# Corner weights and products in PSUM, a shared bank, reordered convolutions and split end copies in a four-stage convolution kernel

**Trace summary.** One profiled execution on the slowest core, in us unless ns is written; L12 is line 12 of the kernel. 1 busy time (PEld: TensorE's weight loads), 2 busy tenths in 40 slices (PEclk: granted clock), 3 DMA queues, 4 the chain that ended last, 5 costly groups with the idle time before them and its releaser, 6 DMA issues.

```text
span 4533.0 us, 74261 instructions
## 1 busy us (share of the span) xinstructions
PE 4221.4 (93%) x24997; PEld 2019.7 (45%) x24997; DVE 2922.9 (64%) x5468; ACT 1808.1 (40%) x1991; POOL 3256.4 (72%) x3094
## 2 busy tenths in 40 slices
PE   2799999999999999999999999999999999999992
PEld 2344444444444444444444444444444444444440
DVE  4556667666766666666667766766676666667552
ACT  1334344334443444444344444443444444444431
POOL 1777777777777777777777777777777777777750
PEclk9899999999999999999999999999999999999995
DMA  3677787877778787777868877787777878778752
GB/s 101 205 226 236 225 247 219 243 227 235 238 233 241 227 251 239 234 241 225 245 218 246 247 229 241 222 247 234 236 239 233 241 226 241 241 230 249 235 184 63
DMA packets 479569, 1024.32 MB, mean 226 GB/s; under 512 B 261924, under 2 KB 298116, under 8 KB 474628
## 3 DMA queue, kind: packets, MB, share of 16 engines
q1 hardware_dynamic: 325636, 516.15, 39.3%
q10 hardware_dynamic: 55296, 302.01, 19.6%
q0 software_dynamic: 98304, 201.52, 15.7%
HBM read 864.66 MB, written 73.99 MB: 207 GB/s over the span
## 4 chain that ended last, share of the span: by engine, by line
PE 68%; DMA 8%; DVE 8%; SPq 5%; POOL 5%; issue 5%; ACT 1%; ACTq 0%; DVEq 0%; POOLq 0%
PE ps_r L1454 48%; POOL ring L600 5%; PE ps_y L1466 5%; PE ps_c L1440 5%; DMA taps_c<-plane_act 4%; PE ps_a L1393 3%; SPq L414 3%; DMA wino<-xn_a 2%; PE ps_t L1480 2%; DMA plane_act<-act_c 2%; DVE ring L1177 1%; DVE col_hat L1166 1%; PE ps_a L1440 1%; PE ps_y L1487 1%; SPq L420 1%
## 5 line engine op out<-in xcount | busy, mean ns | idle before, releaser
L600 POOL DMA_INDIRECT ring<-patch_table,idx_part x3072 | 3248.2, 1057 | 1126.2 <-issue 1114.0
L1454 PE MATMUL ps_r<-select,image 128*128 128x512 f32 x6912 | 3170.2, 604 | 54.4 <-ACT image L661 49.3
L1454 PEld LDWEIGHTS ps_r<-select,image 128*128 128x128 f32 x6912 | 1262.5, 191 | 1452.8 <-issue 1432.8
L1166 DVE TENSOR_TENSOR col_hat<-ps_r,col_hat 128x512 f32<-128x512 f32 x1152 | 794.4, 690 | 1381.1 <-PE ps_r L1454 1339.8
L650 ACT ACTIVATE select<-row_in,minus_row 128x1536 f32<-128x1536 f32 x384 | 605.0, 1575 | 788.3 <-PE ps_r L1454 730.1
L652 ACT ACTIVATE select<-select,one_col 128x1536 f32<-128x1536 f32 x384 | 605.4, 1577 | 12.5
L1177 DVE TENSOR_TENSOR ring<-ring,w_cur 128x768 f32<-128x768 f32 x512 | 486.4, 950 | 20.1 <-DMA ring<-patch_table,idx_part 20.1
L669 ACT COPY samples<-ps_t 128x512 f32<-128x512 f32 x256 | 149.8, 585 | 849.8 <-PE ps_t L1480 849.8
L1466 PEld LDWEIGHTS ps_y<-col_hat,w_dense 128*32 128x32 f32 x9216 | 229.0, 110 | 298.0 <-issue 297.9
L1466 PE MATMUL ps_y<-col_hat,w_dense 128*32 128x128 f32 x9216 | 332.2, 277 | 0.0
L1181 DVE TENSOR_TENSOR ring<-ring 128x384 f32<-128x384 f32 x512 | 282.3, 551 | 4.4
(11 more groups left out here) (230 smaller groups left out, 2300.9 us busy)
## 6 DMA issues: line engine op xcount, KB each, us to landing
row_in<-coord_table ACTq DMA_DIRECT2D x384, 768.0 KB
col_hat<-coord_table SPq DMA_DIRECT2D x384, 768.0 KB
ring<-patch_table,idx_part POOLq DMA_INDIRECT x3072
taps_c<-plane_act SPq DMA_DIRECT2D x144, 268.1 KB
taps_c<-xn_c SPq DMA_DIRECT2D x192, 130.0 KB
coord_table<-wino SPq DMA_DIRECT2D x64, 216.0 KB
wino<-xn_a SPq DMA_DIRECT2D x96, 130.0 KB
plane_act<-act_c SPq DMA_DIRECT2D x192, 65.0 KB
```

What stands on the lines that cost most here:

```text
L600: nc.gpsimd.indirect_dma_start(out=ring[j][:, h % 2, k, :], out_offset=None, in_=table, in_offset=bass.IndirectOffsetOnAxis(ap=idx_part[:, ...
L1166: v.tensor_tensor(hat_t, ps_r[:, (s + t) % 2], hat_t, ALU.mult).then_inc(tile_weighed, 1)
L1454: ins = mm(ps_r[:, (s + t) % 2], image[:, m, t], select[s % 2][:, m], start=(m == 0), stop=(m == PAIRS - 1))
```

**Old kernel.**

| | before |
|---|---|
| median of 3 runs | 4552.56 us (4544.15 to 4554.67) |
| profiled execution, its own time | 4534.8 us |
| span of the profiled execution | 4533.0 us |
| TensorE matmul busy | 4221.4 us (93%) |
| VectorE busy | 2922.9 us (64%) |
| ScalarE busy | 1808.1 us (40%) |
| GpSimd busy | 3256.4 us (72%) |
| mean granted TensorE clock | 0.974 of full speed |

**Computes.**

```python
def _gn(v, G=32, eps=1e-05):              # with 32 channels: mean and variance of every channel plane
    ...
# stage S/A: x + Winograd 3x3 convolution of gn(x) (6x6 tiles in, 4x4 out, weights given in the 36 frequencies)
x = x + _L0_conv_ref(_gn(x), L0_conv_weight, L0_conv_bias)

# deformable 3x3 convolution, 8 groups of 4 channels
def _L1_conv_ref(x, offset_w, offset_b, prelu_a, dconv_w, dconv_b):
    offset = _prelu(_conv2d(x, offset_w, offset_b), prelu_a)     # 18 channels: dy, dx of 9 taps
    return _deform_conv(x, offset, dconv_w, dconv_b)
    # py = h + ky + dy; px = w + kx + dx; y0 = floor(py); x0 = floor(px)
    # corners = [(y0, x0, (y0+1-py)*(x0+1-px)), (y0, x0+1, (y0+1-py)*(px-x0)),
    #            (y0+1, x0, (py-y0)*(x0+1-px)), (y0+1, x0+1, (py-y0)*(px-x0))]
    # sampled = sum over the corners of x[corner] * weight * valid; y = einsum('bgikhw,goik->bgohw', sampled, w) + b
x = x + _L1_conv_ref(_gn(x), ...)

# four binary 3x3 convolutions with batch norm and a 1x1 shortcut, rounded after each
def _L2_conv_ref(x, conv_w, ds_w, bn_gamma, bn_beta, bn_mean, bn_var):
    ...
    out01 = qhtanh(out01) + qhtanh(identity0)
    x_b1l0 = qrelu(qhtanh(out01) + qhtanh(op1))
    out10 = bconv(x_b1l0, 2)
    ...
    return qrelu(qhtanh(op3) + qhtanh(out11))
x = x + _L2_conv_ref(_gn(x), ...)

# 3x3 convolution and an edge branch, weighed by channel attention
def _L3_conv_ref(x, W_conv, b_conv, W_edge, W_att1, b_att1, W_att2, b_att2):
    edge_out = jnp.einsum('oc,bchw->bohw', W_edge, jnp.abs(diff_v))     # diff_v: row above less row below
    combined = THETA * conv_out + (1.0 - THETA) * edge_out
    h = jax.nn.relu(combined.mean(axis=(2, 3)) @ W_att1.T + b_att1)
    attn = jax.nn.sigmoid(h @ W_att2.T + b_att2)
    return combined * attn[:, :, None, None]
x = x + _L3_conv_ref(_gn(x), ...)
```

**Patch.** Six things are changed together.

1. The PSUM tensor `ps_t` (one bank) becomes the second bank of `ps_c`; TensorE waits for ScalarE's last read of that bank before a turn (`LAST_READ`), and for the copy of a turn before it writes a second half of a stage C convolution (`second_bank`).
2. The freed bank is `ps_w`. Once a part, VectorE copies the 96 corner weights per partition of that part into it (`take_weights`). `weigh_corners` becomes two multiplications of 384 elements, the lower corners' into `ps_w`, the upper corners' in place; `add_rows` adds the lower products from `ps_w`.
3. ScalarE does the absolute value and the 1 - |x| of the columns' coordinates, on VectorE before; the sign of `w_dense` goes with it.
4. In a third of a slot TensorE takes stage A ahead of stage C, the offset convolution moves from third (14, 1) to (14, 2), and both halves of the edge convolution run before the wait for `edges`.
5. ScalarE places two of the three parts of `image` in the last slot of the period before.
6. In the fill, the late weights are loaded in slot 0, the table is cleared after them, and VectorE's `prepare_rest` runs before the last slot of period -1 instead of after it. For the first image's stage A and the last image's stage C the tap copies are shared by SyncE's and ScalarE's queues, and the last image's `act_c` is copied straight to the taps instead of by way of `plane_act` in DRAM.

```diff
@@ -75,15 +75,17 @@
 S_DVE = ["moments0", "spread0", "norm0"]
 S_PE = ["mean0", "var0"]
 S_ACT = ["std0"]
-A_DVE = ["freqs", "inverse", "x1", "moments1", "spread1", "norm1", "offsets_read", "index", "selectors", "hats", "weights"]
+A_DVE = ["freqs", "inverse", "x1", "moments1", "spread1", "norm1", "offsets_read", "index", "selectors", "columns", "weights"]
 A_PE = ([f"freq{a}" for a in range(FREQ)] + ["mean1", "var1", "offconva", "offconvb", "offsets"]
         + [f"patch{j}" for j in range(NPATCH)] + ["coords"])
 A_ACT = ([f"freq{a}" for a in range(FREQ)] + ["conv", "std1", "offconva", "offconvb"]
-         + [f"patch{j}" for j in range(NPATCH)] + ["coords"])
+         + [f"patch{j}" for j in range(NPATCH)] + ["coords", "hats"])
 C_DVE = ["moments2", "spread2", "norm2", "relu0", "down", "relu1", "relu2", "x3", "moments3", "spread3", "norm3", "edges",
          "out"]
 C_PE = ["mean2", "var2", "conv0a", "conv0b", "downa", "downb", "conv1a", "conv1b", "conv2a", "conv2b", "conv3a",
         "conv3b", "mean3", "var3", "edgea", "edgeb", "squeeze", "excite"]
+
+LAST_READ = {8: "downb", 11: "conv1b", 14: "conv2b", 17: "conv3b", 23: "excite"}
 C_ACT = ["std2", "conv0a", "conv0b", "downa", "downb", "conv1a", "conv1b", "conv2a", "conv2b", "conv3a", "conv3b",
          "std3", "edgea", "edgeb", "squeeze", "excite"]
 
@@ -267,10 +269,13 @@
         attn = sb("attn", [P, 1])
 
         ps_a = psum("ps_a", [P, 2, HALF])
-        ps_t = psum("ps_t", [P, HALF])
         ps_y = psum("ps_y", [P, P])
+
+        ps_w = psum("ps_w", [P, HALF])
         ps_r = psum("ps_r", [P, 2, HALF])
         ps_c = psum("ps_c", [P, 2, HALF])
+
+        ps_t = ps_c[:, 1]
 
 
         w_freq_in = sem("w_freq_in")
@@ -343,6 +348,9 @@
         coords_t = v_flat.rearrange("p (r s) -> p r s", s=P)[0:DSEL]
         image_next = t_flat[:, 0:PAIRS * WIN * C]
 
+        lower = ps_w[:, 0:GTAPS * 2 * C].rearrange("p (k f) -> p k f", f=2 * C)
+        w_part = ps_w[:, GTAPS * 2 * C:GTAPS * 2 * C + JB * GTAPS * CORNERS].rearrange("p (j k m) -> p j k m", j=JB, k=GTAPS)
+
         zeros = values[:, 0, 0, 0:4].rearrange("p k c -> p (k c)")
 
         def strip_rows(t):
@@ -385,6 +393,21 @@
         prep_small = raw_part(32)
         dense_mask = raw_part(8)
 
+        def copies(dst, src, ks):
+
+
+            for k in ks:
+                dx, s = divmod(k, STRIPS)
+                lo = 1 + XW + s * RS * XW if s > 0 else dx
+                hi = 1 + XW + (s + 1) * RS * XW if s < STRIPS - 1 else dx + XG
+                yield dst[dx * C:(dx + 1) * C, lo - dx:hi - dx], src[s * C:(s + 1) * C, lo - s * RS * XW:hi - s * RS * XW]
+
+        def first_image(n):
+            return known_zero(n)
+
+        def last_image(n):
+            return isinstance(n, int) and n == N - 1
+
         n_weight_dmas = 0
         block = ctx.enter_context(nc.Block())
 
@@ -405,14 +428,10 @@
                 sp.dma_start(t[C:P, 0, 0:W], t[0:P - C, RS, 0:W]).then_inc(done, 16)
                 sp.dma_start(t[0:P - C, RS + 1, 0:W], t[C:P, 1, 0:W]).then_inc(done, 16)
 
-            def copy_taps(dst, src, done):
-
-                for dx in range(SHIFTS):
-                    for s in range(STRIPS):
-                        lo = 1 + XW + s * RS * XW if s > 0 else dx
-                        hi = 1 + XW + (s + 1) * RS * XW if s < STRIPS - 1 else dx + XG
-                        sp.dma_start(dst[dx * C:(dx + 1) * C, lo - dx:hi - dx],
-                                     src[s * C:(s + 1) * C, lo - s * RS * XW:hi - s * RS * XW]).then_inc(done, 16)
+            def copy_taps(dst, src, done, shared):
+
+                for to, frm in copies(dst, src, range(0, SHIFTS * STRIPS, 2 if shared else 1)):
+                    sp.dma_start(to, frm).then_inc(done, 16)
 
             def store_plane(dst, src, done):
 
@@ -435,8 +454,6 @@
             sp.dma_start(slope[:], prelu_a.to_broadcast([P, 1])).then_inc(vec_in, 16)
 
             sp.wait_ge(zeroed, 4)
-            sp.dma_start(table.rearrange("(p q) f -> p q f", p=P),
-                         zeros[:, None, :].to_broadcast([P, 2 * BLOCKS, PATCH])).then_inc(table_cleared, 16)
             for lo in (0, 1 + XW + STRIPS * RS * XW):
                 sp.dma_start(plane_act.ap()[:, lo:lo + 1 + XW], act_c[0:C, 0:1 + XW]).then_inc(planes_cleared, 16)
 
@@ -492,21 +509,23 @@
                     halo(rows_a, halo_a)
 
             def a(n, s):
-                if s == 2 and known_zero(n):
+                if s == 0 and known_zero(n):
                     load_later()
+                    sp.dma_start(table.rearrange("(p q) f -> p q f", p=P),
+                                 zeros[:, None, :].to_broadcast([P, 2 * BLOCKS, PATCH])).then_inc(table_cleared, 16)
                 if s == 10:
                     sp.wait_ge(a_dve.sem, a_dve.at(n, "x1"))
 
                     load_x((n + 1) % N)
                 if s == 12:
                     sp.wait_ge(a_dve.sem, a_dve.at(n, "norm1"))
-                    copy_taps(taps_a, xn_a, taps_a_in)
+                    copy_taps(taps_a, xn_a, taps_a_in, first_image(n))
                 if s in (17, 18):
                     if s == 17 and known_zero(n):
                         sp.wait_ge(table_cleared, 16)
                     store_patches(n, s - 17)
                 if s == 21:
-                    sp.wait_ge(a_dve.sem, a_dve.at(n, "hats"))
+                    sp.wait_ge(a_act.sem, a_act.at(n, "hats"))
                     to = coord_table[bass.ds((n % 2) * ITEMS, ITEMS), :].rearrange("i (r j p) -> j i r p", r=ROWS, j=JB)
                     for j in range(JB):
                         sp.dma_start(to[j], coords_t[j * ITEMS:(j + 1) * ITEMS]).then_inc(coords_out, 16)
@@ -517,8 +536,8 @@
             def c(n, s):
                 if s == 3:
                     sp.wait_ge(c_dve.sem, c_dve.at(n, "norm2"))
-                    copy_taps(taps_c[:], xn_c, taps_c_in)
-                if s in (7, 10, 13):
+                    copy_taps(taps_c[:], xn_c, taps_c_in, last_image(n))
+                if s in (7, 10, 13) and not last_image(n):
                     i = (s - 7) // 3
                     sp.wait_ge(plane_out, n * (PLANE_OUT * (CONVS - 1)) + PLANE_OUT * (i + 1))
                     load_taps(taps_act, plane_act, taps_act_in)
@@ -526,11 +545,14 @@
                     sp.wait_ge(c_dve.sem, c_dve.at(n, f"relu{(s - 6) // 3}"))
                     if known_zero(n) and s == 6:
                         sp.wait_ge(planes_cleared, 16 * 2)
-                    store_plane(plane_act, act_c, plane_out)
+                    if last_image(n):
+                        copy_taps(taps_act, act_c, taps_act_in, True)
+                    else:
+                        store_plane(plane_act, act_c, plane_out)
                 if s == 19:
                     sp.wait_ge(c_dve.sem, c_dve.at(n, "norm3"))
                     halo(rows_c, halo_c)
-                    copy_taps(taps_c[:], xn_c, taps_c_in)
+                    copy_taps(taps_c[:], xn_c, taps_c_in, last_image(n))
                 if s == 23:
                     sp.wait_ge(c_dve.sem, c_dve.at(n, "out"))
                     for k in range(STRIPS):
@@ -651,11 +673,11 @@
                 act.wait_ge(row_in_read, u + 1)
                 nc.scalar.activation(sel, sel, ACT.Relu, bias=one_col[:], scale=-1.0).then_inc(select_made, 1)
 
-            def place_image(n):
-
-                act.wait_ge(image_in, (n + 1) * (16 * 2 * PAIRS))
+            def place_image(n, ts):
+
+                act.wait_ge(image_in, n * (16 * 2 * PAIRS) + 16 * 2 * PAIRS)
                 new = image_next.rearrange("p (m t w c) -> p m t c w", m=PAIRS, t=WT, w=WQ)
-                for t in range(WT):
+                for t in ts:
                     if not known_zero(n):
                         act.wait_ge(rows_made, n * (SLOTS * WT) - (WT - 1 - t))
                     nc.scalar.copy(image[:, :, t].rearrange("p m (c w) -> p m c w", w=WQ), new[:, :, t]).then_inc(image_ready, 1)
@@ -731,6 +753,13 @@
                     act.wait_ge(a_dve.sem, a_dve.at(n, "index"))
                     place(n, 0)
                     place(n, 1)
+
+                if s == 21:
+
+                    act.wait_ge(a_dve.sem, a_dve.at(n, "columns"))
+                    cols = coords_t[:, 2 * PAIRS:]
+                    chain.step(nc.scalar.activation(cols, cols, ACT.Abs))
+                    nc.scalar.activation(cols, cols, ACT.Relu, bias=one_col[0:DSEL], scale=-1.0).then_inc(a_act.sem, 1)
 
             def c_early(n, s):
                 if s == 6:
@@ -778,6 +807,23 @@
                     nc.scalar.activation(hidden[:], ps_c[0:4, 0, 0:1], ACT.Relu, bias=b_att1[:],
                                          scale=1.0 / (H * W)).then_inc(c_act.sem, 1)
 
+            def share_copies(dst, src, done):
+                for to, frm in copies(dst, src, range(1, SHIFTS * STRIPS, 2)):
+                    nc.scalar.dma_start(to, frm).then_inc(done, 16)
+
+            def a_copies(n, s):
+                if s == 12:
```

(94 more changed lines are left out.)

**Forecast.** TensorE was taken as the bound, so only filling its gaps or shortening fill and drain could help. Savings of 84 + 25 + 15 + 10 less 25 gave 109 us: 4444 us predicted, between 4412 and 4495.

**Effect.** The kernel needs nearly the same time, 0.38% less.

| | before | after |
|---|---|---|
| median of 10 runs each | 4544.53 us (4529.33 to 4554.83) | 4528.70 us (4499.65 to 4541.68) |
| ratio, 95% interval | | 0.9962 (0.9944 to 0.9981) |
| span of the profiled execution | 4533.0 us | 4539.9 us |
| mean granted TensorE clock | 0.974 | 0.970 |

The change makes the kernel 0.4% faster, by 16 us; 109 us were forecast. The measured time also lies above the upper end of the forecast range, 4495 us.

What follows compares the result with a forecast made beforehand.

Steps and rivals of the forecast that it cites:

- placing part of `image` early: Full pipeline: ScalarE placing most of the image early meets a 48.1 us wait, of which 43 us were expected to go.
- Stage A ahead of stage C: Full pipeline: this order delays one of the three binary convolutions, so 6 of 15.9 us of waiting go.
- The offset convolution a third later: Full pipeline: the later offset convolution meets a 24.5 us wait, of which 22 us go.
- both halves of the edge convolution ahead of the wait for `edges`: Full pipeline: running both halves before the wait removes 13 of its 14.1 us.
- Running VectorE's preparation before the last slot of the fill: Fill: TensorE waits 33.9 us for this preparation; overlapping it with the first gathers saves 25 us.
- One hop in place of two, and two queues: Drain: copies cost about 13 us each, estimated at 8 after; 15 us saved, some 10 more on other shared copies.
- The shared bank and small shifts: Binary convolutions: second halves wait for ScalarE's copy of the turn; with smaller shifts, a 25 us cost over 16 images.
- VectorE's extra work lies in slack: VectorE: two multiplications for one, the weights' copy and two passes given to ScalarE should cost or give nothing.

**Why the prediction was wrong.**

The prediction was 4444 us, 109 us faster; the kernel became 16 us faster (4544.53 to 4528.70 us). The direction was right and the size was not.

**The main causes.** Two steps make most of the missing 93 us. The first is a saving that was not there: 43 us had been forecast for placing part of `image` early, but the wait that this was to remove is the jump back at the end of the loop's body, a branch on which TensorE spends 6.4 us each time that it is taken. With the image placed in slot 0 again the time is the same, 4527.69 against 4528.70 us.

The second is a new cost: moving the offset convolution one third of a slot later let a 768 KB load run into the one load that TensorE then waits for. The move put the offset convolution behind the second turn of slot 14. ScalarE copies that turn and then issues the next `row_in` load; so this load left 0.7 us after the tap load of the third binary convolution where it had left 7.9 us after it (medians of 15 images). The tap load took 9.4 us where it had taken 6.7 us, and TensorE waited some 5 us in nearly every image, with matmuls at the lower clock behind the wait (a granted clock of 0.60 over the next 7 us in the image shown). With the offset convolution put back alone the kernel took 4498.80 us, and with only the issue of that `row_in` load moved behind the convolution 4494.95 us: 30 and 34 us less than the whole change. The kernel with the convolution put back is 42 us faster than the kernel before the change that was timed beside it (a ratio of 0.9908).

Step by step:

1. *Stage A ahead of stage C delays one of the three binary convolutions and saves 6 us of TensorE's wait for its taps.* This step failed, and its sign was wrong. In third (14, 2) the offset convolution stands ahead of the binary convolution, but before the change it stood ahead of it too, one third earlier. TensorE's work between the second and the third binary convolution is the same in both orders, so nothing was delayed by it. What did move was the turn, ahead of 5.4 us of matmuls, and with it the DMA issue behind its copy. The wait for these taps in the full pipeline went from 15.9 to 77.8 us.

2. *The offset convolution a third later saves 22 of the 24.5 us for which TensorE waited for the taps of stage A.* That wait went, 0.6 us are left, but nothing was saved. This wait and the one for the binary taps lie in series in one stretch of TensorE's list, and what goes at the first comes back at the second: with the two loads kept apart the two waits are 42.4 us together, against 40.4 us before the change (24.5 and 15.9). The forecast had added them as independent terms.

3. *Placing the image early saves 43 us.* This step failed. The wait is that of the jump at the end of the loop's body, and the image was only the last event on record before it ended. After the change the two early parts of the image were placed at 2010.5 us and TensorE still began its next row tile at 2013.92, after 3.79 us of idle time. Four facts show the cause. TensorE's branch instruction takes 6.4 us (the median) each of the 13 times that it is taken, before the change and after it, and 0.08 us the one time that the loop is left; it starts while matmuls are still queued, so that about 3.5 us of it show as a gap. The gap is there at the 13 jumps back alone, and is 0.0 us where the program enters the loop and leaves it (2.9 and 1.5 us before, which is all that placing the image early gave). With the image placed in slot 0 again the time is the same (4527.69 against 4528.70 us). With two periods in the loop's body, so six jumps, the kernel takes 4493.09 us, 36 us less. In the traces of these two kernels the gaps at the starts of the periods differ by 21.9 us and the row tiles behind them by 13.8 us, together 5.1 us for each of the seven jumps: the gap, and matmuls at the lower clock behind it (the six of a row tile take 4.53 us after the jump shown and 2.74 us where no gap stands before them). The wait for the binary taps was also 19 us shorter in that trace, and no run shows why. The Trainium skill, on the page "Runtime: NRT & Kernel Launch", section "Instruction fetch mechanics", says that a taken branch to a place outside the window of loaded code waits until that code has been fetched by DMA. The trace agrees: during each of the 13 branches a 16 KB instruction packet starts 2.9 to 4.1 us after the branch (in the one shown at 2010.86 us, after a branch that starts at 2007.17 us), takes some 1.1 us, and some 1.5 us later the branch ends. That this packet holds TensorE's code is inferred from its time alone.

4. *With both halves of the edge convolution ahead of the wait for `edges`, 13 us of that wait go.* Right: 14.1 us before and none after.

5. *Running VectorE's preparation before the last slot of the fill saves 25 us.* Nearly right in sum: the first row tile starts 21.1 us sooner. The wait for the preparation itself falls by 15.6 us, from 33.9 to 18.3, and one for VectorE ahead of the first Winograd matmuls by 5.9 us, from 22.5 to 16.6.

6. *One hop in place of two, and two queues, save 15 us on the binary taps in the drain and 10 us on the other shared copies.* Too large. The three waits for binary taps at the end went from 39.5 to 30.5 us, 10 us each and not 8; the shared copies gained next to nothing (23.6 to 22.0 us for stage C's float32 taps at the end, 11.2 and 11.3 us for the first image's). The last period and the drain are 9.5 us shorter together.

7. *The shared bank and small shifts cost 25 us.* Too large, as far as the traces show it: with the offset convolution put back, so that the taps are in time, the weight loads of the binary convolutions wait 9.1 us in all for the copies of the turns. No run gives the turns a bank of their own again. The ScalarE read that each turn now waits for is never what ended a wait.

8. *VectorE's extra work lies in slack.* Right. With the corner weights and products back in SBUF the kernel takes 4535.79 us against 4528.70, with an interval of the ratio that overlaps that of the kernel after, and the wait for the taps stays (75.7 us). (GpSimd, said to have a quarter or more to spare, was busy for 381.7 of the 500 us from 2000 to 2500 us, which leaves a little less than a quarter.)

In all: 43 us of the forecast could not be had, since they belonged to the loop; 28 us (22 and 6) had been forecast for two waits in series whose sum did not change; and the collision of the two loads cost some 30 us more. The profiled pair shows the balance: 36 us gained in the fill, the first two periods and the end, 43 us lost in the 13 regular periods. That profiled execution after was the longest of its kernel; by the medians the balance is a gain of 16 us.

**What to carry to other kernels.**

When work is moved on one engine, look at what now comes earlier, not only at what comes later: an instruction that is freed sooner can release a large load on another queue, and that load takes bandwidth from the one that the critical engine needs next. A wait that recurs once per iteration at the start of a loop's body may be the jump itself, whatever releaser the profile names; compare it with the first and the last iteration, which have no jump, and look up how long the branch instruction itself takes. And waits in series on one engine are not independent terms of a sum: shortening the first brings the engine to the second sooner.

**What the runs showed of the hardware.**

- The jump back costs TensorE about 3.5 us of idle time and 1.7 us of slower matmuls; the branch instruction itself takes 6.4 us when it is taken and 0.08 us when it is not. What the other engines pay changes with the code: ScalarE's next instruction came 0.2 us after its jump with the image placed in slot 0 and 4.6 us after it (median of 13; 2010.34 to 2014.91 us in the one shown) with two copies ahead of the jump, and VectorE's 6.0 and 3.3 us. The page of the profile counts 167 instruction packets on the second of the two instruction queues after, against 101 with the image in slot 0. Why an engine goes on at once in one case and not in the other stays open.
- GpSimd's gathers took 1057 ns each before, 1003 ns with the corner weights and the lower products in PSUM, and 1045 ns with them back in SBUF and the rest of the change kept. The Trainium skill, on the page "SBUF — State Buffer", section "Who interferes with whom", says that a VectorE instruction with two inputs in SBUF contends with GpSimd instructions that read SBUF. The trace agrees in the direction: each of these multiplications and additions had two inputs in SBUF before and has one now. That a gather is such a reading instruction is not shown here. GpSimd was not what the time hung on, so it gave nothing.
- VectorE pays for the split: two multiplications of 384 elements take 556 and 547 ns where one of 768 took 950 ns.
